# A transformer-like chain of attention and ffn layers on one core: triangular weights, first ffn products and the two-point attention are moved

### What does this kernel compute?

```python
x = x + gated_attention(ln(x))   # 8 heads, causal; scores * decay * level weights, out norm
x = x + fp4_ffn(ln(x))           # 128 -> 352 -> 128, x and hidden rounded to fp4 in blocks of 16
x = x + rotary_attention(ln(x))  # 16 heads of 8, softmax over 1024 keys
x = x + fp4_ffn(ln(x))           # the same weights
x = x + linear_attention(ln(x))
x = x + butterfly_ffn(ln(x))     # 128 -> 512 -> gelu -> 128
x = x + two_point(ln(x))         # softmax over the 2 batches of each token, out_w, + out_b
x = x + butterfly_ffn(ln(x))     # the same weights

# gated attention, per head: level of key s for query t is 1 + floor(log2(t - s))
A = scores * exp(G[t] - G[s]) * lam[t, level(t - s)]      # masked to s <= t
y = A @ v

# two-point attention, i and j the two batches
w = softmax over j of -|q_i - q_j|^2 / sqrt(8)
```

### What was edited?

The triangular weights go from VectorE (`ts` in `clamp`, `small_clamp`) to ScalarE (Identity with scale and bias, behind each decay), at once for all tiles. The transposes of the ffn weights and of its first four tiles are done inside `prep` of the second batch; their early rounding to fp4 is two steps earlier in GpSimd's order for the first group. In both ffns the first gate and up products stand right behind the last sums of the attention, ahead of the norms of the last tokens; the second ffn's order of rounding jobs changes too. In the second ffn the rotary attention's last output products, residuals and statistics come behind the first gate products and behind the first hidden rounding. The two-point attention's first projection goes between the output products of the butterfly ffn's last group, the norms of groups 2 and 3 go from VectorE to ScalarE, the bias goes from two GpSimd additions to a TensorE product with a row of ones, and the first two of four hidden products of the last ffn stand ahead of the last transposes.

```diff
         NPREP = len(prep_items(0))
         LG_BANK = [4, 5, 0, 1]
...
+            def ffn_weights(what):
+                if what == "gate":
+                    pe.wait_ge(q_done, 2)
+                    pe.wait_ge(x_ready[1], NI - 1)
+                elif what == "tokens":
+                    pe.wait_ge(ffw_ready, 3)
+                    pe.wait_ge(q_done, q_index(0, "x", 0) + 1)
+                else:
+                    pe.wait_ge(ffw_ready, 1 if what == "up" else 2)
+                if what == "tokens":
+                    for t in range(GROUP):
+                        last = nc.tensor.transpose(bank(6)[:, P * t:P * t + P], XN[:, t, :], ident)
+                    last.then_inc(xt_psum[1], 1)
+                    return
+                for c in range(3):
+                    n = FCH[c]
+                    if what == "down":
+                        last = nc.tensor.transpose(PS[0:n, 6 * BANK + P * c:6 * BANK + P * c + P],
+                                                   FWD[:, P * c:P * c + n], ident)
+                    else:
+                        last = nc.tensor.transpose(bank(6)[:, P * c:P * c + n],
+                                                   FWR[0:n, 3 * (what == "up") + c, :], ident[0:n, 0:n])
+                last.then_inc(ffw_psum, 1)
             def prep(b):
                 for r, (kind, k) in enumerate(prep_items(b)):
                     n = b * NPREP + r
+                    if n in FFN_AT:
+                        ffn_weights(FFN_AT[n])
                     if n == GATE_SUMS_AT:
                         gate_sums()
...
+            def first_tokens():
+                pe.wait_ge(q_done, q_index(1, "x", 0) + 1)
+                for t in range(GROUP):
+                    last = nc.tensor.transpose(bank(4)[:, P * t:P * t + P], XE[:, t, :], ident)
+                last.then_inc(xt_psum[3], 1)
+            def output_products():
+                for n in range(NG // NB):
+                    pe.wait_ge(ao_ready, n + 1)
+                    for t in range(GROUP):
+                        last = mm(bank(6 + n)[:, P * t:P * t + P], AOT[:, n, P * t:P * t + P], BWO,
+                                  start=True, stop=True)
+                    last.then_inc(bo_psum, 1)
             def ffn(f):
...
                         pe.wait_ge(h_ready, n)
+                    else:
+                        pe.wait_ge(weighted, 2 + NT * H)
...
-                if f == 0:
-                    weight_transposes()
...
+                        output_products()
                     if f == 0 and p == 0 and stop >= 6:
                         butterfly_columns()
                     if f == 0 and p == 2 and stop >= 6:
...
+                first_tokens()
                 pe.wait_ge(d_left, len(D_AT))
                 for n, g in enumerate(range(NG // NB, NG)):
                     for t in range(GROUP):
-                        last = nc.tensor.transpose(bank(n)[:, P * t:P * t + P], AO[:, GROUP * g + t, :], ident)
+                        last = nc.tensor.transpose(bank((5, 7)[n])[:, P * t:P * t + P], AO[:, GROUP * g + t, :], ident)
                     last.then_inc(ao_psum, 1)
-                for n in range(NG // NB):
-                    pe.wait_ge(ao_ready, n + 1)
-                    for t in range(GROUP):
-                        last = mm(bank(6 + n)[:, P * t:P * t + P], AOT[:, n, P * t:P * t + P], BWO,
-                                  start=True, stop=True)
-                    last.then_inc(bo_psum, 1)
             rotary_attention()
             ffn(1)
...
+            def two_point_projection(n):
+                pe.wait_ge(xt_ready[6], 2 if n < 2 else NG)
+                if n == 0:
+                    pe.wait_ge(sw_ready, 3)
+                if n >= 2:
+                    pe.wait_ge(so_ready, n - 1)
+                for b in range(NB):
+                    for i in range(2):
+                        T = b * NI + 2 * n + i
+                        last = mm(bank(2 * (n % 2) + b)[:, 2 * D * i:2 * D * i + 2 * D],
+                                  XNT[:, P * T:P * T + P], SQZ, start=True, stop=True)
+                last.then_inc(sz_psum, 1)
...
+                else:
+                    hidden(1, 0, range(BFC // 2, BFC))
...
-                        butterfly_tokens(1, 0)
+                def sums(n):
+                    if n == 0:
+                        pe.wait_ge(x_ready[6], NT)
+                    else:
+                        pe.wait_ge(x_ready[7], 4 * n)
                     pe.wait_ge(so_left, n + 1)
-                    if n >= 1:
-                        pe.wait_ge(x_ready[7], 4 * n)
                     for k in range(4):
+                        mm(bank(6)[:, P * k:P * k + P], ones[0:1, :], SBO[0:1, :], start=True, stop=False)
                         last = mm(bank(6)[:, P * k:P * k + P], SOT[:, n % 2, P * k:P * k + P], SWT[:, 1, :],
-                                  start=True, stop=True)
+                                  start=False, stop=True)
                     last.then_inc(sy_psum, 1)
+                two_point_projection(1)
+                two_point_tokens(2)
+                transposes(0)
+                two_point_tokens(3)
+                sums(0)
+                two_point_projection(2)
+                transposes(1)
+                sums(1)
+                two_point_projection(3)
+                transposes(2)
+                sums(2)
+                butterfly_tokens(1, 0)
+                hidden(1, 0, range(BFC // 2))
+                transposes(3)
...
                                      scale=-1.0).then_inc(decay_ready, 1)
+                for c in range((i >= 2) + (i >= 4)):
+                    nc.scalar.activation(WT[:, k, P * c:P * c + P], tril, ACT.Identity,
+                                         bias=SP[:, T, bass.ds(h * LV + (8 + c), 1)],
...
                 k_ln = 1 + 2 * f
-                load_table(ACT.Silu)
-                layer_norm_finish(k_ln, NG - 1 if f == 0 else NG // NB)
-                evac_xt(k_ln, 0, 4)
                 if f == 0:
-                    act.wait_ge(ffw_psum, 1)
-                    nc.scalar.copy(WGUT[:].rearrange("p (c n) -> p c n", c=2),
-                                   PS[:, 0:2 * BANK].rearrange("p (c n) -> p c n", c=2)[:, :, 0:FF]).then_inc(ffw_ready, 1)
-                    nc.scalar.copy(WDT[:, 0:2, :].rearrange("p c n -> p (c n)"), bank(2, 2 * P)).then_inc(ffw_ready, 1)
-                    nc.scalar.copy(WDT[0:FCH[2], 2, :], bank(2, 3 * P, FCH[2])[:, 2 * P:]).then_inc(ffw_ready, 1)
+                    load_table(ACT.Silu)
                 for p in range(NT // 2 + 2):
                     n = f * (NT // 2) + p
...
                         nc.scalar.activation(SG[p % 2], gates, ACT.Silu).then_inc(sg_ready, 1)
+                    if p == 0:
...
                         nc.scalar.activation(PSLOT[n % NP], slot, ACT.Exp).then_inc(a_left, 1)
+                        if e == LAST_S2:
...
                         nc.scalar.copy(OS[:, c, :], bank(PV_BANK)).then_inc(os_ready, 1)
+                evac_xt(3, 0, 4)
                 for n in range(NG // NB):
...
-                first(0)
-                evac_xt(6, BF_ORDER[2], 7, 2)
-                for n in range(NS):
+                def exponentials(n):
                     act.wait_ge(sd_ready, n + 1)
                     nc.scalar.activation(SE, SDD, ACT.Exp, scale=-(DH ** -0.5)).then_inc(se_ready, 1)
-                    if n == 1:
-                        evac_xt(6, BF_ORDER[3], 7, 3)
-                    if n + 1 < NS:
-                        first(n + 1)
-                    else:
-                        layer_norm_finish(7, BF_ORDER[0])
-                        load_table(ACT.Gelu)
+                def transposed(n):
                     act.wait_ge(so_psum, n + 1)
                     if n >= 2:
                         act.wait_ge(sy_psum, n - 1)
                     nc.scalar.copy(SOT[:, n % 2, :], bank(4 + n % 2)).then_inc(so_left, 1)
+                first(0)
+                act.wait_ge(xn_ready[6], 2 * GROUP)
+                layer_norm_finish(6, BF_ORDER[2])
+                exponentials(0)
+                first(1)
+                evac_xt(6, BF_ORDER[2], 7, 2)
+                layer_norm_finish(6, BF_ORDER[3])
+                transposed(0)
+                exponentials(1)
+                evac_xt(6, BF_ORDER[3], 7, 3)
+                first(2)
+                transposed(1)
+                exponentials(2)
+                first(3)
+                layer_norm_finish(7, BF_ORDER[0])
+                transposed(2)
+                exponentials(3)
                 evac_xt(7, BF_ORDER[0], 7, 0)
+                load_table(ACT.Gelu)
+                transposed(3)
...
                     dve.wait_ge(decay_ready, 2 * it + (T * H + k - 1))
-                    dve.wait_ge(ew_ready, ew_ready_at(T, it, k, -2))
                 ts(CL[:, k, :], GB[:, i, bass.ds(h, 1), :].rearrange("p o s -> p (o s)"),
```

(198 more changed lines are left out.)

14 lines of the change are left out of this document (2 added, 12 removed).

### Where does the old version spend its time?

How to read it: one execution, slowest core, us unless ns; L and a number is a source line. 1 busy time by engine, 2 the same in 40 slices (tenths; PEclk the granted TensorE clock), 3 DMA queues, 4 the chain that set the end, 5 groups by cost and what they waited for, 6 DMA issues and landing times. The chain is left out here.

```text
span 1161.4 us, 18909 instructions
## 1 busy us (share of the span) xinstructions
PE 1003.8 (86%) x6123; PEld 588.9 (51%) x6123; DVE 902.2 (78%) x2246; ACT 647.3 (56%) x1083; POOL 525.6 (45%) x818
## 2 busy tenths in 40 slices
PE   6989999996899995577999999999999766688878
PEld 4467887845678874454222222232222234566656
DVE  5676986536899763999999999999999579587561
ACT  3654555333455543144488888878888722354343
POOL 1255654204665431464566737874532335403331
PEclk9989999998999998797599999999999978699979
DMA  6743232504332202000000001111110000000001
GB/s 186 243 148 120 82 100 67 187 1 146 111 108 73 73 0 69 0 1 1 1 1 1 1 19 38 55 37 56 44 49 1 4 22 1 0 1 2 1 1 37
DMA packets 50408, 60.56 MB, mean 52 GB/s; under 512 B 2154, under 2 KB 46098, under 8 KB 49812
## 3 DMA queue, kind: packets, MB, share of 16 engines
q1 hardware_dynamic: 50324, 59.51, 15.9%
HBM read 40.56 MB, written 18.94 MB: 51 GB/s over the span
## 5 line engine op out<-in xcount | busy, mean ns | idle before, releaser
L2118 DVE TENSOR_REDUCE BIG<-PS 128x1 f32<-128x512 f32 x512 | 319.1, 683 | 22.8 <-PE PS L1075 21.2
L1569 ACT ACTIVATE MID<-PS 128x1024 f32<-128x1024 f32 x193 | 192.0, 1025 | 36.1 <-PE PS L1085 34.4
L1075 PE MATMUL PS<-MID 64*128 64x512 bf16 x512 | 164.5, 402 | 7.9 <-DVE BIG L2118 3.7
L1085 PE MATMUL PS<-MID 64*128 64x512 bf16 x512 | 125.6, 386 | 2.8 <-ACT MID L1569 2.1
L1075 PEld LDWEIGHTS PS<-MID 64*128 64x128 bf16 x512 | 38.2, 94 | 171.8 <-DVE BIG L2118 148.4
L1099 PE MATMUL PS<-MID,BIG 128*32 128x512 f32 x772 | 113.9, 606 | 0.2
L825 PEld LDWEIGHTS PS<-BIG,MID 128*128 128x128 f32 x832 | 97.3, 192 | 6.4 <-issue 3.8
L796 PE MATMUL PS<-BIG,XNT 128*128 (+4 forms) x256 | 100.0, 513 | 0.0
L2351 POOL TENSOR_TENSOR MID<-MID 128x256 f32<-128x256 f32 x64 | 48.9, 765 | 110.3 <-ACT MID L1416 106.0
L1430 ACT COPY MID<-PS 128x512 f32<-128x512 f32 (+3 forms) x128 | 58.4, 508 | 72.4 <-PE PS L815 72.3
L825 PE MATMUL PS<-BIG,MID 128*128 (+1 forms) x832 | 98.1, 275 | 0.0
(11 more groups left out here) (326 smaller groups left out, 2242.6 us busy)
## 6 DMA issues: line engine op xcount, KB each, us to landing
skew<-MID SPq DMA_DIRECT2D x16, 1024.0 KB, 4.7
MID<-skew SPq DMA_DIRECT2D x16, 1024.0 KB, 5.6
BIG<-sums SPq DMA_DIRECT2D x2, 2048.0 KB, 11.7
MT<-in_L_ffn_up_weights SPq DMA_DIRECT2D x5, 512.0 KB, 3.8
NW<-in_L_ffn_down_weights SPq DMA_DIRECT2D x5, 512.0 KB, 3.6
BIG<-sums SPq DMA_DIRECT2D x4, 512.0 KB, 4.5
BIG<-sums SPq DMA_DIRECT2D x2, 1024.0 KB, 7.2
NW<-in_L_ffn_up_weights SPq DMA_DIRECT2D x4, 512.0 KB, 3.7
```

The source lines that it names most:

```text
L1075: mm(d_bank(D_AT[e]), Q1T[u % 2][rows, h // 2, P * i:P * i + P], KT[u % 2][rows, h // 2, BANK * c:BANK * c + BANK], start=True, stop=True) ...
L1085: last = mm(slot[:, BANK * k:BANK * k + BANK], KT[u % 2][rows, r, P * j:P * j + P], Q2T[rows, r, BANK * c:BANK * c + BANK], start=True, st ...
L1569: nc.scalar.activation(PSLOT[n % NP], slot, ACT.Exp).then_inc(a_left, 1)
L2118: nc.vector.reduce_max(MX[:, u % 2, i, h, c:c + 1], d_bank(n), AX.X).then_inc(d_left, 1)
```

### How long did it take before?

| what | value |
|---|---|
| median of three runs | 1161.85 us |
| the profiled execution: own time, span | 1163.23 us, 1161.4 us |
| TensorE matmul busy | 1003.8 us (86%) |
| VectorE busy | 902.2 us (78%) |
| ScalarE busy | 647.3 us (56%) |
| GpSimd busy | 525.6 us (45%) |
| mean granted TensorE clock | 0.94 |

### What was expected?

TensorE was taken to bound the gated attention's large tiles (40.00 of 40 us) and VectorE the ffn (38.38 of 40). First ffn, second ffn and two-point attention summed to 1162 - 7 - 4 - 6 = 1145 us, range 1136 to 1157.

### Faster or slower?

New time over old: 1.0036, so close to no change.

The kernel after takes 1165.41 us (median of 17 runs, 1162.04 to 1168.47), the kernel before 1161.14 (17 runs beside them, 1157.59 to 1165.25). The ratio is 1.0036, with a 95% interval of 1.0023 to 1.0048: slower by some 4 us, where 1145 us was forecast. The profiled execution of after took 1166.19 us with a span of 1164.4 us; the 1163.23 and 1161.4 us of before stand ahead of the prediction.

A forecast was written before the change was run, and what follows sets the result against it.

The forecast's parts named there:

- The triangular weights on ScalarE are nearly free: Gated attention's large tiles: TensorE binds, so moving the weights brings next to nothing; 160 ops, 66 us, fit ScalarE's waits.
- The rival that the prediction named: Large tiles: ScalarE weights delay the copy TensorE awaits by half of 52 us, adding 26: 1171 us; slower overall 0.07.
- The first ffn's first products behind the last sums: First ffn: gate product starts at the attention's end, about 9 us off; moved transposes and waits cost 2; net -7.
- The second ffn, 4 us: Second ffn: gate product some 8 us earlier, less about 4 us of VectorE residuals and statistics; net -4.
- The two-point attention, 6 us and 1 us for the bias: Two-point attention: distances 5 us sooner, hidden products about 2 us, bias products give 1 us back; net -6.
- the third round's distances: Two-point attention: without third norm and GpSimd addition, and with first projection early, they come about 5 us sooner than 1112.10.
- The half of the hidden products that was moved ahead: Last ffn: half of the hidden products, about 2 us, no longer stands behind the last transposes.

### Why the prediction failed: a one-row product before every output product

The forecast was 1145 us, a sum of three gains on 1162: 7 us in the first ffn, 4 in the second, 6 in the two-point attention. The kernel took 1165.41 us, 4 more than before. The first gain came, the second almost not at all, and in place of the third 16.5 us were lost: one-row bias products between the output products of the two-point attention, much of the time at half clock, made its four rounds 15.6 us longer, and the 7 us that the rest of the step was to gain did not show.

**The triangular weights on ScalarE are nearly free: right.** The forecast was that TensorE binds the large tiles and that 160 ops of 0.41 us fit into ScalarE's waits. They took 0.48 us each, and as neighbours overlap 71 us in all (128 in the large tiles, 32 in the small ones). ScalarE's waits for transposed blocks in the large tiles fell from 72.4 to 50.9 us, and TensorE stayed busy for 40.00 of 40 us from 140 to 180 us at full clock. The groups by line, operation and shape of after, ScalarE alone from 20 to 450 us (busy, mean ns of one | idle before and its releasers):

```profile
L1471 ACT ACTIVATE MID<-CST,SP,DLT 128x128 f32<-128x128 f32 x128 | 55.5, 484 | 0.0
L1486 ACT COPY MID<-PS 128x512 f32<-128x512 f32 x80 | 44.9, 582 | 50.9 <-PE PS L844 50.9
...
L1500 ACT ACTIVATE MID<-CST,SP,DLT 128x128 f32<-128x128 f32 x32 | 15.4, 482 | 0.0
```

The rival that the prediction named, these ops delaying the copies that TensorE needs and ending at 1171 us, did not happen: the first batch ended 0.4 us earlier and the second, behind its preparation, 2.4 us earlier (1.0 behind before it, 1.4 ahead after it). That VectorE was relieved of these ops may be why; it was not isolated.

**The first ffn's first products behind the last sums: right, and worth more.** Forecast: 9 us less the 2 us of the moved transposes. The gate product started at 441.95 us in place of 452.77 us, 10.8 us ahead, and 1.4 us of that lead had come before the ffn, so 9.4 us came off here; the moved transposes and their waits cost 1.4 us in the preparation. The lead was 11.1 us at VectorE's last hidden product and 12.7 us at the end of the rotary attention; where the last 1.6 us came from is not shown. TensorE of after, from the timeline, the last sums and the first gate products with nothing between:

```profile
438.37 3.74 PE L854 MATMUL PS<-BIG,MID 128*128 128x128 f32 x32
441.95 2.53 PE L998 MATMUL PS<-WGUT,XNT 128*128 128x352 f32 x8
```

**The second ffn, 4 us: missed, about half a microsecond came.** Its first hidden product was 21.9 us ahead where the rotary attention's end had been 12.7 us ahead, so 9.2 us were won; the forecast had the gate product 8 us earlier, and it was 7.7 (910.57 us in place of 931.00, less the 12.7). The two residuals and sets of statistics took 3.9 us of VectorE inside the ffn, as forecast. What the forecast left out is ScalarE's order: both norms stand ahead of the second Silu, and they wait for those statistics. The rows of the second pair of tiles, timeline of after, all engines:

```profile
915.03 2.60 PE L998 MATMUL PS<-WGUT,XNT 128*128 128x352 f32 x8
...
919.52 0.68 DVE L2145 TENSOR_TENSOR X<-X,PS 128x512 f32<-128x512 f32 x1
...
924.89 1.65 ACT L1424 ACTIVATE XN<-X,nmr,rs_y 128x128 f32<-128x128 f32 x4 [10.99 <-POOL nmr L2408]
...
926.92 1.65 ACT L1424 ACTIVATE XN<-X,nmr,rs_y 128x128 f32<-128x128 f32 x4 [0.39 <-POOL nmr L2408]
928.47 0.73 ACT L1573 ACTIVATE MID<-PS 128x704 f32<-128x704 f32 x1
...
929.31 0.89 DVE L2138 TENSOR_TENSOR MID<-MID,PS 128x704 f32<-128x704 f32 x1 [5.90 <-ACT MID L1573]
```

The second gate products had ended at 917.6 us; their Silu came at 928.47 us, 10.8 us later, behind two norms that this pair did not need, and VectorE, which bounds this ffn, stood idle for 5.90 us. 3.9 and 5.9 us are 9.8, about the 9.2 us won; at the third pair the lead was back at 12.7 us, and at the last it was 13.2. A norm that is moved back behind a product has to be moved back on every engine that holds a part of it.

**The two-point attention, 6 us and 1 us for the bias: wrong, and the step that failed.** The prediction put the bias products at 1 us. They made the four rounds of output products 15.6 us longer, 21.8 us in place of 6.3, and that is the main cause of the measured outcome: the tail from the last group's output products on is 16.5 us longer (87.4 us against 70.9). Three things went into the miss, by estimates from these rows. First, the number: 16 bias products are as many as the output products themselves, and at the plain rate of before alone they would have cost 4.6 us at full clock (0.29 each), not 1. Second, the alternation: a product takes 0.42 us at full clock and 0.72 at half when one-row and 128-row products take turns, against 0.29 and 0.52 in the plain row; at full clock the number and the alternation together come to 8.7 us. Third, the clock: TensorE was at half clock for 37.5 us and once more for 6.8 us, against two times 6.8 us in before, which makes the other 6.9 of the 15.6 us.

The gains of this step did not come as forecast either. Beside the bias it was to win 7 us: 5 by an earlier third round and 2 by the hidden products. The rounds explain 15.6 of the 16.5 us lost, so all the rest of the tail together won nothing. Up to the first round's output products, with the third norm and the GpSimd additions gone and the first projection early, the lead grew by 1.0 us (14.5 us against the 13.5 at the last group's output products). That the GpSimd additions had slowed VectorE would fit: beside one of them a 128x256 product of before took 1.27 us where the same one took 0.43 in the other rounds. But the third round's distances, forecast 5 us sooner, began at 1099.69 us in place of 1112.10, 12.4 us ahead, so that 1.1 us had been given back; the first round had by then become 4.0 us longer, and without that they would have been 2.9 us sooner, as an estimate.

The half of the hidden products that was moved ahead stood at 1120.98 us at half clock, 3.74 us for two of them, in front of the last transposes: at 1119.46 us the third round's products had ended, so the last ones, ready for transposing since 1116.0 us, began at 1124.56. So the hidden products stood on the chain ahead of work that was ready; such an order can gain only while the transposes are not.

Why one row costs more than its columns is not shown. The Trainium skill, TensorEngine Tiling (Array Packing), section Key Properties, states that changing the tiling mode, not just the tile, drains TensorE; a product of one row among products of 128 rows would be such a change, if it is placed in a smaller row tile, which no row here shows. If it is one, each product pays a drain on top of its columns by that rule, and the trace agrees so far that something is paid on both sides of each change: 0.42 against 0.29 us. The weight loads show a difference too: in the alternating row each begins with its own product (1090.48 and 1090.49 us), while that of the next projection, from one 128-row product to another, begins 0.21 us ahead of it (1095.20 and 1095.41).

Nor is it shown what held the clock down. It had fallen at 1087.0 us, 2.8 us ahead of the first bias product and after TensorE had waited 2.28 us for the first round's weighting, so the bias products did not begin it; before had two falls in the same attention, the first 1.6 us behind a wait of 3.03 us, the second within one of 4.16 us, and came back after 6.8 us each time. That the slow rounds kept it down would fit: the clock came back at 1124.6 us, right behind hidden products of 512 columns, and fell again at 1128.0 us in the middle of the fourth round, which TensorE had run without a wait since 1125.93. The Trainium skill, TensorE: Matmul & The Clock Gate, section What's actually happening, says that the clock is set by how busy the array has been recently. By the busy rows alone this trace does not follow that (26.61 of 30 us busy at 0.50, 20.60 of 30 at 0.89); the ends of matmuls in these rows are modelled, so a row shown as busy need not be an array at full work, and the two can both hold.

### What carries over to other kernels?

A bias in TensorE is not free because it has one row: count it as a product of its columns, ask what stands before and behind it, and take its price at the clock that the rows of that stage show; where a bias is the only reason for small products in a chain of rounds, adding it on an idle engine is the thing to beat (not run here). When work is taken off the path by an order of instructions, follow its parts on every engine: the second ffn won 9 us up to its first hidden product, and lost 4 of them to residuals and statistics on VectorE and 6 to two norms that stood ahead of a Silu on ScalarE. And compare two traces event by event before believing a total: here 13.5 us of true gain lay under a total that was 4 us worse.

### What did the runs show of the hardware?

- Alternating one-row and 128-row f32 products of 128 columns take 0.42 us each from start to start at full clock and 0.72 us at half, in the same trace; products of 128 rows in a row take 0.29 and 0.52 us (a round of four, to the end of its last).
- One-row products among themselves were quick: eight matmul instructions of one row and one column each, for a column of biases, start within 0.8 us in both traces, at full clock.
- The granted clock stayed at half for 37.5 us while TensorE was shown busy 26.61 of 30 us; it had fallen behind a wait of 2.28 us, and came back during hidden products of 512 columns.
- A ScalarE op with scale and bias from columns took 0.48 us for 128x128, in the attention's tiles (482 to 484 ns in the mean) as in the norms (482 ns); neighbours overlap, so that four norms in a row took 1.65 us, 0.41 each, and the 128 ops of the large tiles 55.5 us, 0.43 each.
- An elementwise product of 128x256 f32 on VectorE took 1.27 us beside a GpSimd addition of 128x512 in before, and 0.42 to 0.43 us in the other rounds; seen once, and not isolated by a run.
